# Taps of a mixed 3x3 convolution kept by output half, with the middle row of taps mixed in float32 on VectorE and ScalarE

### Which function is being tuned?

```python
pooled = jnp.mean(x, axis=(2, 3))
att = jax.nn.sigmoid(pooled @ att_w.T + att_b)           # 16 x 4
agg_w = jnp.einsum('nk,kocij->nocij', att, weight)       # 16 x 256 x 256 x 3 x 3
...
out = jax.vmap(conv_one)(x, agg_w)                       # 3x3, padding 1
...
return x + _L0_conv_ref(_gn(x), L0_conv_weight, L0_conv_att_w, L0_conv_att_b)
```

### What was edited?

- The mix on TensorE keeps the outer rows of taps (ky 0 and 2): six tiles, three for each output half. The middle row (ky 1) is held in float32 in `W_PART`, and is mixed by one ScalarE operation (`begin_part`) and three VectorE operations (`add_part`) of 128 x 768 for each output half, so two and six for a sample.
- `Us`, `G` and the tiles are laid out by output half `o`. A group of matmuls waits for its own output half of the taps.
- `u_pair`, `v_pair` and `v_single` are cut into `u_begin`/`u_end` and `v_begin`/`v_end`; the small operations of the statistics are single functions that stand between long ones. All engines get a new order, which now runs over the border of two samples.
- Attention is computed for all four weight sets on every partition (`att4`) and reduced with a mask.
- Prologue: weights arrive by output half, the bound of the weights and their scale are found for each half, two of the first four `norm` calls change engine or place, and turning the tiles into float16 parts takes three samples.

```diff
-PART = 512
-FULL, REST = divmod(WG, PART)
-TAKES = CT * FULL + 1
+TILES = ((0,), (0,), (0,), (1,), (1,), (1,),)
+TAKES = len(TILES)
+SPLIT = ((5, 4), (3, 2), (1, 0))
...
+        W_PART = sb("W_PART", [P, CT, K, HALF], F32)
...
             def group(n, k, o):
-                    pe.wait_ge(u_lo, count(U_LO, n, [(c, j) for c in range(CT)]))
+                    pe.wait_ge(u_lo, reached(U_LO, n, [(o, j)]))
...
+            def u_begin(n, o, j):
+                t, = temps(n, "U", o, j)
+                dve.wait_ge(taps_taken, taps_of(n, o))
+                temps_free(n, "U", o, j)
+                combine(t[:, 0:HALF], taps(o, 2), POINT[j] ** 2, taps(o, 0)).then_inc(t_made, 1)
+
+            def u_end(n, o, j):
...
+                dve.wait_ge(part_added, reached(PARTS, n, [(o, K - 1)]))
+                dst = e_free(n, "U", o, j)[:, 0:HALF]
...
+            def add_part(n, o, k):
+                if k == 1:
+                    dve.wait_ge(part_begun, reached(PARTS_BEGUN, n, [(o,)]))
+                else:
+                    dve.wait_ge(part_added, reached(PARTS, n, [(o, k - 1)]))
+                combine(taps(o, 1), W_PART[:, o, k, :], att4[:, k:k + 1], taps(o, 1)).then_inc(part_added, 1)
...
+            def begin_part(n, o):
...
+                act.activation(taps(o, 1), W_PART[:, o, 0, :], ACT.Copy, scale=att4[:, 0:1]).then_inc(part_begun, 1)
...
             def epoch(n, b, more):          # VectorE, a piece of the new order
...
                 take_other(n, 8, 0)
+                if more:
+                    add_part(n + 1, 0, 1)
+                    d_last(n + 1)
+                    v_end(n + 1, 1 - b, 0, 3)
+                    add_part(n + 1, 0, 2)
                 take_other(n, 9, 1)
```

More of the change, by code:

```diff
@@ L62, with places @@
       -PA ** 3 * UNSCALE / F_A, -UNSCALE / F_B, UNSCALE / F_A, PB ** 3 * UNSCALE / F_B)
-E_FIRST = [
[3 rows of a table removed]
-]
-E_LATER = [
[3 rows of a table removed]
-]
-E_ORDER = (E_FIRST, E_LATER)
+def places(first, later, last=None, has=None):
+    order = []
+    for n in range(N):
+        now = last if last and n == N - 1 else later
+        for ahead, *item in (first if n == 0 else now):
+            sample = ahead if n == 0 else n + ahead
+            if sample < N and (has is None or has(sample, *item)):
+                order.append((sample, *item))
+    return {item: i + 1 for i, item in enumerate(order)}, order
@@ new lines @@
+GROUPS_AT_FIRST = [
[5 rows of a table added]
+]
+GROUPS_AT_LATER = [
[3 rows of a table added]
+]
+GROUPS_AT = places(GROUPS_AT_FIRST, GROUPS_AT_LATER)
+MIXES_FIRST = [
+    (0, 2), (0, 0), (0, 1), (0, 5), (0, 4), (0, 3), (1, 1), (1, 0), (1, 2), (1, 5), (1, 3), (1, 4)
+]
+MIXES_LATER = [
+    (1, 0), (1, 1), (1, 2), (1, 4), (1, 5), (1, 3)
+]
+MIXES = places(MIXES_FIRST, MIXES_LATER)
+E_MADE_FIRST = [
[6 rows of a table added]
+]
+E_MADE_LATER = [
[3 rows of a table added]
+]
+E_MADE = places(E_MADE_FIRST, E_MADE_LATER)
+T_MADE_FIRST = [
[5 rows of a table added]
+]
+T_MADE_LATER = [
[3 rows of a table added]
+]
+T_MADE = places(T_MADE_FIRST, T_MADE_LATER)
@@ new lines @@
+U_LO = places(U_LO_FIRST, U_LO_LATER)
+TAKES_DVE_FIRST = [
+    (0, "other", 2, 1), (0, "other", 3, 0), (0, "other", 3, 1), (0, "other", 2, 0), (0, "edge", 4, 1), (0,
+    "edge", 5, 1), (0, "edge", 5, 0), (0, "rows", 3, 1), (0, "rows", 3, 0), (0, "edge", 4, 0), (0, "other", 9,
+    0), (0, "other", 8, 0), (0, "other", 9, 1), (0, "other", 8, 1), (0, "rows", 9, 0), (0, "edge", 11, 0), (0,
+    "rows", 9, 1), (0, "edge", 10, 0), (0, "edge", 10, 1), (0, "edge", 11, 1), (1, "other", 2, 1), (1, "other",
+    2, 0), (1, "other", 3, 0)
+]
@@ new lines @@
+TAKES_DVE_LATER = [
+    (0, "other", 3, 1), (0, "edge", 4, 1), (0, "edge", 5, 0), (0, "edge", 5, 1), (0, "rows", 3, 0), (0, "edge",
+    4, 0), (0, "rows", 3, 1), (0, "other", 9, 0), (0, "other", 8, 1), (0, "other", 8, 0), (0, "other", 9, 1),
+    (0, "rows", 9, 0), (0, "edge", 11, 0), (0, "edge", 11, 1), (0, "edge", 10, 0), (0, "rows", 9, 1), (0,
+    "edge", 10, 1), (1, "other", 2, 0), (1, "other", 2, 1), (1, "other", 3, 0)
+]
+TAKES_DVE_LAST = [
+    (0, "other", 3, 1), (0, "edge", 4, 1), (0, "edge", 5, 0), (0, "edge", 5, 1), (0, "rows", 3, 0), (0, "edge",
+    4, 0), (0, "rows", 3, 1), (0, "other", 9, 0), (0, "other", 8, 1), (0, "other", 8, 0), (0, "other", 9, 1),
+    (0, "rows", 9, 0), (0, "rows", 9, 1), (0, "edge", 10, 0), (0, "edge", 10, 1), (0, "edge", 11, 0), (0,
+    "edge", 11, 1)
+]
@@ new lines, with is_split @@
+PARTS_LATER = [
+    (1, 1, 1), (1, 0, 1), (1, 0, 2), (1, 0, 3), (1, 1, 2), (1, 1, 3)
+]
+PARTS = places(PARTS_FIRST, PARTS_LATER)
+PARTS_BEGUN_FIRST = [
+    (0, 0), (0, 1), (1, 0), (1, 1)
+]
+PARTS_BEGUN_LATER = [
+    (1, 1), (1, 0)
+]
+PARTS_BEGUN = places(PARTS_BEGUN_FIRST, PARTS_BEGUN_LATER)
+TILES = (
+    (0,), (0,), (0,), (1,), (1,), (1,),
+)
+PART = 512
+TAKES = len(TILES)
+SPLIT = ((5, 4), (3, 2), (1, 0))
+def is_split(n, at):
+    return n < len(SPLIT) and at < len(SPLIT[n])
+W_HI_FIRST = [
+    (0, 0), (0, 1)
+]
@@ L167 @@
+W_HI_LATER = [
+    (0, 1), (0, 0)
+]
+W_HI = places(W_HI_FIRST, W_HI_LATER, None, is_split)
+W_LO_FIRST = [
+    (0, 0), (0, 1)
+]
+W_LO_LATER = [
+    (0, 1), (0, 0)
+]
+W_LO = places(W_LO_FIRST, W_LO_LATER, None, is_split)
+PER_O = 3
+assert PER_O * PART == 2 * HALF
 EB = 4
-PART = 512
-FULL, REST = divmod(WG, PART)
-assert CT == 2 and CT * REST == PART and NE % EB == 0
+NS = 8
 MIX_BANKS = 3
-TAKES = CT * FULL + 1
-TILE_TAKES = (FULL + 1, TAKES)
 SLAB = JT * PART
-def conv_kernel(nc, x_cols, x_flat, w, att_wt, att_b, out_flat):
+KEPT = (0, 2, 1)
@@ new lines, in conv_kernel @@
+        biased = small[:, 4:8]
+        ex = small[:, 8:12]
+        att4 = small[:, 12:16]
+        mask = small[:, 16:20]
+        weighed = small[:, 20:24]
+        logit = small[:, 24:28]
+        ws_all = small[:, 28:32]
+        sums8 = small[:, 32:36]
+        nk = small[:, 36:38]
+        total = small[:, 38:40]
+        own = small[:, 40:42]
+        off_sq = small[:, 42:44]
+        rstd = small[:, 44:46]
+        shift = small[:, 46:48]
+        off = small[:, 48:50]
+        sq = small[:, 50:52]
@@ new lines, in conv_kernel @@
+        std0 = small[:, 52:54]
+        rs0 = small[:, 54:56]
+        quo = small[:, 56:58]
+        std = small[:, 58:60]
+        pooled = small[:, 60:62]
+        spare = small[:, 62:63]
+        att = small[:, 63:64]
+        warm = small[:, 64:66]
+        eight = small[:, 66:67]
+        us_first = small[:, 67:75]
+        us_all = small[:, 75:83]
+        attw_flat = small[:, 83:91]
+        sums_flat = small[:, 91:107]
+        ws_first = early[:, 0:4]
+        first_zero = early[:, 4:7]
@@ new lines, in conv_kernel @@
+        first_one = early[:, 7:10]
+        us_row = early[:, 10:18]
+        first_row = early[:, 18:21]
+        wtop_all = early[:, 21:22]
+        wall = early[:, 22:24]
+        mv_flat = early[:, 24:28]
+        masked, ex1 = biased, ex
+        ws, us, first_scale = (ws_first, ws_all), (us_first, us_all), (first_zero, first_one)
+        attw = attw_flat.rearrange("p (c k) -> p c k", k=K)
+        s1, s2 = [sums_flat[:, 2 * CT * CH * i:2 * CT * CH * (i + 1)].rearrange("p (c q) -> p c q", c=CT) for i in range(2)]
@@ L340, in v_in, with e_buf, temps, u_flat @@
             return Vs[:, j, part, c, TR * (first + kx - 1):TR * (last + kx - 1)]
-        def of(orders, n):
-            return orders[min(n, len(orders) - 1)]
-        def e_buf(n, it):
-            return E[:, of(E_ORDER, n).index(it) % EB, :]
-        def u_flat(j, part, c):
-            return Us[:, j, part, c].rearrange("p o k n -> p o (k n)")
-        def mix_part(ap, m):
-            if m == FULL:
-                return ap[:, :, FULL * PART:WG]
-            c, at = (0, m) if m < FULL else (1, m - FULL - 1)
-            return ap[:, c, PART * at:PART * (at + 1)]
-        def halves(ap):
-            return ap[:, 0:CT * TAPS].rearrange("p (o n) -> p o n", o=CT)
+        def e_buf(n, *item):
+            return E[:, (E_MADE[0][(n, *item)] - 1) % EB, :]
+        def temps(n, *item):
+            last = T_MADE[0][(n, *item)]
+            return [(T1, T2)[at % 2] for at in ((last - 2, last - 1) if item[0] == "V" and item[2] in (1, 3) else (last - 1,))]
+        def u_flat(o, j, part):
+            return Us[:, o, j, part].rearrange("p c k n -> p (c k n)")
+        def mix_part(m):
+            return G[:, TILES[m][0]].rearrange("p k n -> p (k n)")[:, PART * (m % PER_O):PART * (m % PER_O + 1)]
+        def taps(o, ky):
+            return G[:, o, KEPT[ky], :]
         def beside(k, o):
@@ L365, in bank, with reached, taps_of, slot_used @@
             return pS[:, 0:U] if beside(k, o) else pM[:, CT * (k % 2) + o, 0:U]
-        def count(orders, n, items):
-            order = of(orders, n)
-            return n * len(order) + max(order.index(item) for item in items) + 1
-        def done_in(n, groups):
-            order = of(GROUP_ORDER, n)
```

(285 more changed lines are left out.)

1317 lines of the change are left out of this document (687 added, 630 removed), and 34 rows, old and new, of tables (E_FIRST, E_LATER, E_MADE_FIRST, E_MADE_LATER).

### Where does the old version spend its time?

One profiled execution on the slowest core, in us unless ns is written; L12 is line 12 of the kernel. 1 busy time (PEld: TensorE's weight loads), 2 busy tenths in 40 slices (PEclk: granted clock), 3 DMA queues, 4 the chain that ended last, 5 costly groups with the idle time before them and its releaser, 6 DMA issues.

```text
span 1293.8 us, 22659 instructions
## 1 busy us (share of the span) xinstructions
PE 1257.1 (97%) x8612; PEld 724.6 (56%) x8612; DVE 1182.8 (91%) x1791; ACT 952.0 (74%) x1540; POOL 73.5 (6%) x99
## 2 busy tenths in 40 slices
PE   2899999999999999999999999999999999999999
PEld 0455555555555555555555555555555555555555
DVE  6999999999999998989989898998989999898993
ACT  4986796977968687786868778777786868768531
POOL 0000000000000000000000000000000000000000
PEclk9999999999999999999999999999999999999999
DMA  9315645457454545535355553545535355553345
GB/s 379 127 66 154 184 109 141 159 151 218 107 133 126 148 135 154 153 76 140 96 150 154 130 133 92 132 129 154 153 76 145 95 149 151 154 126 81 92 110 146
DMA packets 31212, 178.15 MB, mean 138 GB/s; under 512 B 3712, under 2 KB 4224, under 8 KB 28800
## 3 DMA queue, kind: packets, MB, share of 16 engines
q1 hardware_dynamic: 20880, 117.49, 24.6%
q0 software_dynamic: 8928, 49.78, 22.7%
q10 hardware_dynamic: 1296, 9.44, 1.7%
HBM read 115.87 MB, written 51.38 MB: 129 GB/s over the span
## 4 chain that ended last, share of the span: by engine, by line
PE 70%; DVE 11%; ACT 8%; DMA 5%; issue 5%; SPq 0%; DVEq 0%; ACTq 0%; POOL 0%
PE pM L503 56%; PE pS L503 8%; PE pG L474 6%; DMA X<-x_cols_dram 3%; DMA X<-x_flat_dram 3%; ACT X L1105 2%; DVE E L663 2%; ACT Vs L1047 1%; DVE T L626 1%; DVE Us L676 1%; DVE Vs L681 1%; DVE T L657 1%; DVE E L649 1%; ACT unused L1136 1%; DVE X L792 1%
## 5 line engine op out<-in xcount | busy, mean ns | idle before, releaser
L503 PE MATMUL pM<-Vs,Us 128*128 128x385 f16 (+1 forms) x6048 | 1008.7, 328 | 4.7 <-DVE Us L676 2.3
L503 PEld LDWEIGHTS pM<-Vs,Us 128*128 128x128 f16 x6048 | 590.3, 98 | 416.2 <-issue 13.3
L1047 ACT CAST Vs<-E 128x784 f16<-128x784 f32 x192 | 159.0, 842 | 129.8 <-PE pM L503 52.2
L626 DVE SCALAR_TENSOR_TENSOR T<-X 128x784 f32<-128x784 f32 x192 | 180.3, 967 | 17.6 <-ACT X L1105 16.2
L681 DVE TENSOR_TENSOR Vs<-E,Vs 128x784 f16<-128x784 f32 x192 | 182.5, 968 | 1.9 <-ACT Vs L1047 1.8
L1062 ACT ACTIVATE Us<-E 128x768 f16<-128x768 f32 x120 | 97.7, 838 | 91.1 <-DVE E L663 90.7
L503 PE MATMUL pS<-Vs,Us 128*128 128x385 f16 (+1 forms) x864 | 150.0, 328 | 0.7 <-ACT TA L1075 0.7
L474 PE MATMUL pG<-W,D 128*32 128x512 f16 (+1 forms) x1628 | 104.2, 411 | 28.1 <-DVE D L762 24.1
L649 DVE SCALAR_TENSOR_TENSOR E<-T 128x784 f32<-128x784 f32 x128 | 119.1, 972 | 2.2
L1136 ACT ACTIVATE unused<-X,small 128x784 int8<-128x784 f32 x120 | 113.8, 948 | 7.4
L663 DVE SCALAR_TENSOR_TENSOR E<-G,T 128x768 f32<-128x768 f32 x128 | 117.0, 955 | 2.2
(11 more groups left out here) (89 smaller groups left out, 687.6 us busy)
## 6 DMA issues: line engine op xcount, KB each, us to landing
X<-x_cols_dram SPq DMA_DIRECT2D x64, 840.0 KB, 5.8
X<-x_flat_dram POOLq DMA_DIRECT2D x62, 784.0 KB, 8.0
out_dram<-X SPq DMA_DIRECT2D x62, 784.0 KB, 4.1
W<-w_dram SPq DMA_DIRECT2D x9, 1024.0 KB, 19.4
G<-W ACTq DMA_DIRECT2D x9, 1024.0 KB, 7.3
X<-x_flat_dram SPq DMA_DIRECT2D x2, 784.0 KB, 4.9
out_dram<-X SPq DMA_DIRECT2D x2, 392.0 KB, 3.3
out_dram<-X SPq DMA_DIRECT2D x4, 196.0 KB, 2.7
```

The costliest lines, as they stand in the source:

```text
L503: mm = pe.matmul(bank(k, o)[:, TR * first:TR * last], Us[:, j, a, c, o, kx, :], v_in(j, b, c, kx), start=(at < 2 and i == 0), stop=(i == 3 ...
L626: return dve.scalar_tensor_tensor(out=dst, in0=a, scalar=scale, in1=d, op0=ALU.mult, op1=ALU.add)
L1047: act.copy(v_out(j, 0), e_buf(n, ("V", chunk, j))).then_inc(v_hi, 1)
```

### How long did it take before?

| | before |
|---|---|
| time, median of 3 (lowest to highest) | 1295.03 us (1294.37 to 1295.25) |
| span of the profiled execution | 1293.8 us |
| TensorE busy | 1257.1 us, 97% |
| VectorE busy | 1182.8 us, 91% |
| ScalarE busy | 952.0 us, 74% |
| GpSimd busy | 73.5 us, 6% |
| matmuls of the convolution (L503), sum of both rows | 1158.7 us |
| matmuls of the mix (L474) | 104.2 us |
| copies of mixed taps out of PSUM (L1099), 144 of them | 83.0 us |
| chain of waits that ended last | TensorE 70%, VectorE 11%, ScalarE 8%, DMA 5% |
| granted clock of TensorE over the slices | 9 tenths or more in all 40 |

### What was expected?

The prediction took TensorE to bound the kernel, with VectorE just fitting under it. From 1295 us it took 24 for the steady samples and 4 at the start, the end unchanged: 1267 us, range 1258 to 1285.

### Faster or slower?

Slower: a run takes 27.2% more time than it did.

The changed kernel takes 1647.35 us (median of 4 runs, 1645.19 to 1650.13) against 1295.14 us before: a ratio of 1.2722, 95% interval 1.2704 to 1.274. It is slower by 352 us, far outside the forecast range.

What follows compares the result with a forecast made beforehand.

Steps and rivals of the forecast that it cites:

- I expect 0.3 to 0.5 us a sample of the gain to be lost in waits between the engines: Steady samples: with VectorE 1.5 us under TensorE, waits between engines cost this much, so 23 to 25 us of gain stay.
- has room: ScalarE, steady part: loses three copies, gains two operations, and has room, being busy 676.59 of 880 us.
- TensorE bounds the kernel; three of nine tiles less are 30 us: Steady part: TensorE busy 878.36 of 880 us; a third less mix saves 2.0 us a sample, 30 us over 15.
- VectorE at about 73.5 us a sample: VectorE per sample: 71.6 us busy plus 5.3 us of additions, less 3 to 4 us from packing small operations between long ones.
- VectorE still fits in: Steady samples: VectorE, with six more operations, stays 1.5 us under TensorE's new 75.1 us, so removed matmul time shortens the kernel.
- the forecast of 24 in fifteen: Steady part: 24 us gained over the 15 samples behind the first, after waits between engines.
- The strongest way to the other side is VectorE as the bound, about 1303 us: Small operations hide less, VectorE bounds at 77.5 to 78 us a sample; slower by over 0.2% at 0.08 overall.
- At the start 4 us are gained: Prologue: first convolution matmul, at 51.79 us, needs one half of the taps; 5 us earlier, counted as 4 for VectorE's new operations.

### Why was the prediction wrong?

**The main cause.** In the new order ScalarE runs passes over the next sample's input before that input can be there. The buffer that this input is loaded into still holds the output of the sample before, so it comes free only through a chain of add by transfer, store, and load, about 22 us long in both kernels. Before, ScalarE came to its first pass over the second image half when the data was about to land and waited 1.5 us; now it comes there right behind the first PSUM read of the sample and stands about 22 us in each of 14 samples, 311.9 us in all. Behind it in its order is the call that frees TensorE's PSUM bank, so TensorE stands too: 318.4 us in 15 waits. Two runs show the cause from both sides. With two calls of the squares moved back, and nothing else, the changed kernel went from 1647 to 1414 us. With one such call moved forward in the kernel *before*, and nothing else, that went from 1295 to 1547 us. Two more places of the same kind lay behind this one: VectorE's first reduce of the next sample's statistics, and ScalarE's passes over the first image half. With the reduce moved back as well (and ScalarE's passes over the second half further back) the kernel took 1362 us, and with the passes over the first half moved too ("all three places moved" below; every operation of the change is kept) 1305 us: 342 of the 352 us back.

**The step that failed** was "I expect 0.3 to 0.5 us a sample of the gain to be lost in waits between the engines". It was a guess laid on top of sums of busy time. The prediction counted what each engine has to do and did not follow any semaphore of the new order back to its transfer. Of ScalarE it said only that it "has room": it had room (918.8 us busy, 952.0 before), but in the wrong order. What was needed could be seen: in the new kernel `squares(n + 1, 1 - b, 1, 0)` ahead of `take_first(n, 1, 0)`, and in the trace of before the first pass over the same image half 22.7 us behind the release of the chain. In place of 0.3 to 0.5 us, TensorE's idle time grew by 345 us, about 23 us for each of 15 samples.

**"TensorE bounds the kernel; three of nine tiles less are 30 us"**: the size was right. The mix went from 104.2 to 73.9 us of TensorE time, 30.3 us less. But in the changed kernel TensorE, idle 381.6 us, no longer set the time, so the 30 us could not come through.

**"VectorE at about 73.5 us a sample"**: near. In the kernel with all three moves VectorE is busy 847.46 of 880 us; from the first reduces at 337.7 and 1189.5 us, eleven samples apart, a sample lasts 77.4 us, so VectorE is busy 74.6 us of it. The estimate had taken 1.1 us too little.

**"VectorE still fits in"**: only just, and the 30 us did not come through. With all three places moved the kernel took 1305 us, not 1267. Over eleven samples it took 851.8 us, and the kernel before 849.8 (324.1 to 1173.9 us). TensorE was busy 834.9 us of them where it had been 848.2: the mix took 19.8 us less, but the convolution matmuls some 8 us more at full clock, and TensorE stood idle 16.9 us where it had been 1.6. Nearly all of that idle time, 16.3 us, is spent waiting for VectorE's low parts of the input. Leaving out four of the six additions of each sample in that kernel gave 8 us (1297 us), so their VectorE time is a part of it, not all. Against the forecast 38 us are missing: about 20 in these eleven samples (18 us shorter by the forecast of 24 in fifteen, 2 longer as measured) and 18 outside them, 7 of these at the start (below). Whether another order would bring them was not tried; my own moves also packed the small operations more closely, which may cost some of it.

**"The strongest way to the other side is VectorE as the bound, about 1303 us"**: this was not what made 1647 us. In the changed kernel itself the same four additions left out gave 26.5 of 352 us.

**"At the start 4 us are gained"**: none. The first convolution matmul comes at 55.01 us in the changed kernel, and also with all three places moved, and came at 51.79 before: 3 us lost where 4 had been counted as gained. The first mix waits for its attention values until 32.8 us, before until 24.1: two passes for the bound of the weights (1.71 and 2.28 us), the normalisation of one piece (1.12 us), eight row combinations and a first float32 addition stand ahead of them on VectorE.

**The clock** added to it. Convolution matmuls took 1194.9 us of TensorE time instead of 1158.7, 36 us more, most of it because TensorE came out of each hole at half clock: 0.50 granted for 2.9 us behind a hole of 23 us, in which it had been busy 0.11 us. The rows of 162 matmuls behind 13 such holes took 28.3 to 29.6 us each, where one without a hole ahead of it took 26.82: 28 us together. With the three places moved they took 1160.9 us.

**The order of an engine is its dependency.** The Trainium skill (TensorE: Matmul & The Clock Gate, section "Architectural detail: the array is 16× 32×32, not 1× 128×128") says that ScalarE and VectorE queues are strict FIFO. The trace agrees: `take_first` had its inputs ready and ran 2.0 us behind the start of the pass that had waited 22.41 us, never ahead of it.

### What carries over to other kernels?

When the order of an engine is rewritten, follow each call that reads transferred data back to the issue of its transfer, through what frees the buffer, and compare that length with the time at which the new order gets there; sums of busy time don't show it. Put the reading of a late transfer behind all that other engines need from this one, not ahead of it. When one such wait is taken away, look for the next: here three places stood before the same kind of chain, and the moves there were worth 233, 52 and 57 us. The queue that issues the transfers has an order too: one load sat behind a store that it did not need.

### What did the runs show that I had not expected?

- Four VectorE additions of 128 x 768 left out of each sample, 3.7 us of work, gave 26.5 us (one run) where ScalarE stood longest, 4 us (within the spread) in the kernel with two of the places moved, and 8 us with all three moved. The price of work off the path is not a constant of the kernel.
- Issuing one of two loads ahead of the other store in the changed kernel was worth 51 us (one run) without any change to an engine that computes.
- An `add_part` operation (two float32 operands in SBUF, with a scalar read per partition) took 1012 ns, where the tap operation of the same 128 x 768 shape with a constant took 952 ns. In the changed kernel the operation that makes the low parts of the taps shows the same: median 1019 ns with a scalar per partition, 954 ns without.
- The chain of about 22 us from release to the first pass over the data was the same to within a microsecond in three kernels whose times differ by up to 352 us: 21.7 us in the changed kernel, 22.1 in the kernel before with one pass moved forward, 22.7 in the kernel before, each in one sample.
